# Splitting the layer norm of an attention stage in two, and moving its side work by one step

### Which function is being tuned?

```python
x = _layernorm(x + attn(x, w_qkv, w_out))      # causal softmax attention
x = _layernorm(x + ffn(x, w_up, w_down))       # ternary weights, RMS norm, exact GELU

def _ternary_linear(x, w):
    alpha = jnp.mean(jnp.abs(w))
    w_t = jnp.sign(w) * (jnp.abs(w) > 0.5 * alpha)
    rms = jnp.sqrt(jnp.sum(x * x, -1)) / jnp.sqrt(d)
    return (x / (rms + EPS)) @ w_t.T
```

### Which lines change?

The norm of a row tile is emitted in two parts: the statistics at key step k = 2 of a head pair, the rest (Ln, Exp, normalising, spill) at k = 4; before, all of it was emitted at k = 3. The load of x for row tile ti + 2 is emitted right behind the spill of ti, the first two ahead of chunk 0; before, it was emitted with the projection that uses it. Side work of `pend_end` is emitted from k = 5 on, at odd k where nj > 16, in place of from k = 4 on and even k. `budget` stays (2 items where nj <= 12, else 1). The loop behind the last chunk empties both lists.

```diff
                 def emit_proj_mm_a(cc, tt):
                     ti = 4 * cc + tt
-                    if ti >= 2:
-                        y.wait(("spill", ti - 2))
-                    E.ydma(("xf", ti), xfy[:, ti % 2, :],
-                           x_hbm[128 * ti:128 * ti + 128, :])
                     t.wait(("aTe", ti))
...
                     v.bn_aggr(bns[:, 12:14], bns[:, 0:12])
                     v.mark(("yag", ti))
+                    pend_ln2.append((emit_proj_ln2, cc, tt))
+
+                def emit_proj_ln2(cc, tt):
+                    ti = 4 * cc + tt
                     a.wait(("yag", ti))
...
                     E.ydma(("spill", ti),
                            x1_hbm[128 * ti:128 * ti + 128, :],
                            xfy[:, ti % 2, :])
+                    if ti + 2 < NT:
+                        y.wait(("spill", ti))
+                        E.ydma(("xf", ti + 2), xfy[:, ti % 2, :],
+                               x_hbm[128 * (ti + 2):128 * (ti + 2) + 128,
+                                     :])
...
                     if c == 0:
+                        E.ydma(("xf", 0), xfy[:, 0, :], x_hbm[0:128, :])
+                        E.ydma(("xf", 1), xfy[:, 1, :], x_hbm[128:256, :])
...
-                            if k == 3 and pend_ln:
+                            if k == 2 and pend_ln:
                                 fn, cc2, tt2 = pend_ln.pop(0)
+                                fn(cc2, tt2)
+                            if k == 4 and pend_ln2:
+                                fn, cc2, tt2 = pend_ln2.pop(0)
                                 fn(cc2, tt2)
...
-                            elif p >= 1 and k >= 4 and (k % 2 == 0
+                            elif p >= 1 and k >= 5 and (k % 2 == 1
                                                         or nj <= 16):
                                 drain_end(p - 1,
                                           budget=(2 if nj <= 12 else 1))
...
-                while pend_end or pend_ln:
-                    while pend_ln:
-                        fn, cc2, tt2 = pend_ln.pop(0)
-                        fn(cc2, tt2)
+                while pend_end or pend_ln or pend_ln2:
+                    while pend_ln or pend_ln2:
+                        if pend_ln:
+                            fn, cc2, tt2 = pend_ln.pop(0)
+                            fn(cc2, tt2)
+                        while pend_ln2:
+                            fn, cc2, tt2 = pend_ln2.pop(0)
+                            fn(cc2, tt2)
                     if pend_end:
                         drain_end(99)
```

More of the change, by code:

```diff
@@ L608, in phase2 @@
                 pend_ln = []
+                pend_ln2 = []
                 def drain_in():
```

### Where does the old version spend its time?

One profiled execution on the slowest core, in us unless ns is written; L12 is line 12 of the kernel. 1 busy time (PEld: TensorE's weight loads), 2 busy tenths in 40 slices (PEclk: granted clock), 3 DMA queues, 4 the chain that ended last, 5 costly groups with the idle time before them and its releaser, 6 DMA issues. The chain is left out here.

```text
span 3446.8 us, 52714 instructions; the slowest of 8 cores (3437.5 to 3446.8 us)
## 1 busy us (share of the span) xinstructions
PE 2655.3 (77%) x19808; PEld 1323.4 (38%) x19808; DVE 970.9 (28%) x2483; ACT 1853.7 (54%) x2165; POOL 115.7 (3%) x231
## 2 busy tenths in 40 slices
PE   5995456667777777778777788334599999999998
PEld 2443123333333333334334444122344444444444
DVE  5443344333332322221311111454411111111111
ACT  2453113446576777877887887355433434343443
POOL 0000000000000000000000000000000000000000
PEclk9998667776787888877888755656699999999999
DMA  6666201010100101001000000343311111111111
GB/s 133 158 159 135 34 7 44 19 43 20 41 22 26 38 1 38 26 1 38 26 1 13 20 20 1 116 156 103 93 37 40 47 47 46 31 46 47 46 31 37
DMA packets 54922, 171.26 MB, mean 50 GB/s; under 512 B 6545, under 2 KB 6546, under 8 KB 54674
## 3 DMA queue, kind: packets, MB, share of 16 engines
q1 hardware_dynamic: 37730, 134.33, 12.0%
q0 software_dynamic: 16944, 33.56, 6.9%
HBM read 167.87 MB, written 33.55 MB: 58 GB/s over the span
## 5 line engine op out<-in xcount | busy, mean ns | idle before, releaser
L38 ACT ACTIVATE p_sb<-sc,negC 128x1024 bf16<-128x1024 f32 (+3 forms) x1152 | 1160.3, 1041 | 510.8 <-PE pvB L38 488.6
L38 PE MATMUL sc<-QT,KT 64*128 64x512 bf16 (+3 forms) x2304 | 523.9, 447 | 195.9 <-ACT p_sb L38 191.6
L38 PE MATMUL dwn<-wdnT,hTs 128*128 128x512 bf16 x2048 | 460.5, 381 | 8.7 <-ACT hTs L38 8.7
L38 PE MATMUL upq<-wupT,x1Ts 128*128 128x512 bf16 x2048 | 453.9, 380 | 6.5 <-DVE x1Ts L38 2.0
L38 PE MATMUL pvA<-VS,p_sb 128*128 128x65 bf16 x4224 | 369.8, 213 | 54.5 <-DVE recs L38 23.3
L38 PE MATMUL pvB<-VS,p_sb 128*128 128x65 bf16 x4224 | 371.6, 214 | 39.2 <-DVE attO L38 39.2
L38 PEld LDWEIGHTS pvA<-VS,p_sb 128*128 128x128 bf16 x4224 | 219.2, 106 | 387.8 <-issue 384.3
L38 ACT ACTIVATE h_sb<-upq,r_all 128x512 bf16<-128x512 f32 x256 | 175.2, 685 | 227.5 <-PE upq L38 224.5
L38 PEld LDWEIGHTS upq<-wupT,x1Ts 128*128 128x128 bf16 x2048 | 198.5, 98 | 256.4 <-issue 23.3
L38 PEld LDWEIGHTS dwn<-wdnT,hTs 128*128 128x128 bf16 x2048 | 196.2, 98 | 234.5 <-issue 17.1
L38 PEld LDWEIGHTS sc<-QT,KT 64*128 64x128 bf16 x2304 | 132.1, 96 | 377.8 <-issue 348.4
(11 more groups left out here) (107 smaller groups left out, 1867.8 us busy)
## 6 DMA issues: line engine op xcount, KB each, us to landing
wr<-w_up SPq DMA_DIRECT2D x64, 512.0 KB, 5.0
wr<-w_down SPq DMA_DIRECT2D x64, 512.0 KB, 4.6
xb<-x POOLq DMA_DIRECT2D x64, 256.0 KB, 4.5
xfy<-x SPq DMA_DIRECT2D x32, 512.0 KB, 4.3
x1spill<-xfy SPq DMA_DIRECT2D x32, 512.0 KB, 2.6
x1f<-x1spill SPq DMA_DIRECT2D x32, 512.0 KB, 5.4
out<-outs SPq DMA_DIRECT2D x32, 512.0 KB, 6.3
x1b<-x1spill POOLq DMA_DIRECT2D x32, 256.0 KB, 4.7
```

The costliest lines, as they stand in the source:

```text
L38: getattr(self.real, op)(*args, **kw))
```

### How fast was the old version?

| what | value |
|---|---|
| time, median of 2 runs | 3446.03 us (3444.69 to 3447.37) |
| the profiled execution's own time | 3448.31 us |
| span of its slowest core | 3446.8 us |
| TensorE matmul busy | 2655.3 us (77%) |
| VectorE busy | 970.9 us (28%) |
| ScalarE busy | 1853.7 us (54%) |
| exponentials of stage 2 (ScalarE) | 1160.3 us, 1152 instructions |
| ScalarE idle before them, released by TensorE's pvB | 488.6 us |

### Did it help?

About level: a run takes 0.23% less time than it did.

| | before | after |
|---|---|---|
| median of the runs compared side by side | 3448.84 us (17 runs) | 3443.03 us (18 runs) |
| ratio, 95% interval | | 0.9977, 0.9968 to 0.9985 |
| the profiled execution's own time | 3448.31 us | 3438.15 us |
| span of its slowest core | 3446.8 us | 3436.6 us |
| TensorE / VectorE / ScalarE busy | 2655.3 / 970.9 / 1853.7 us | 2663.8 / 970.0 / 1853.8 us |

The change makes the kernel 0.23% faster, by 0.0023 x 3448 = 7.9 us.

What follows compares the result with a forecast made beforehand. ScalarE's exponentials and TensorE's scores and value products were taken to alternate in the attention stage. Terms -2 (split), -3 (tail) and +4.9 us (exposed chain) gave about 0, put at -1 for small gains: 3445 us, range 3430 to 3457.

Steps and rivals of the forecast that it cites:

- the part of the sum for the chunks: Attention stage without its tail: 2 us saved by the split norm, against 4.9 us lost to side work running exposed.
- The exposed chain: End of the second chunk: last queries' squares, then next chunk's bound, no longer fit three slots and run exposed, costing 4.9 us.
- the shift of the side work in the later chunks: Later chunks: side-work slots move by one step and their number suffices, so no time was put on it.
- 2.0 us is left for 28 norms: Attention stage before the tail: ScalarE's wait for the norm's statistics, the most the split could save, 2.0 us.
- VectorE's waits for the reload hide: Attention stage: VectorE's 49.9 us of waits for x hide; TensorE's 13.0 us in 12 waits are about the sum's length.
- some 3 back: Tail behind the last exponential: reloads leave earlier, no longer behind a later store, returning some 3 of 9.5 us of waits.

### Why was the prediction right, and where it missed?

**The main cause.** The change gained 7.9 us (ratio 0.9977, 0.9968 to 0.9985), mainly because the side work now stands one key step further behind the layer norm, so that TensorE comes later to what VectorE makes behind a norm. With that shift alone the kernel reached 0.9966 (0.9944 to 0.9988), and the eight chunks of the attention stage (512 query rows each; all figures here are means over the cores) took 1731.1 us in place of 1743.1. Two waits of TensorE inside the chunks cover these 12.0 us. For the squares of the next queries, which VectorE makes and TensorE adds up, it waited 63.3 us in place of 71.2, and for the residual sum 21.5 in place of 26.9. That is 13.3 us together; smaller waits grew, and busy time fell by 2.4. In the whole change only the gain at the squares is left, with 65.2 us; the wait for the sum is 27.5 us, no shorter than before. These 6.0 us are the size of the gain of the chunks, 5.7 us. The tail gave 3.0 us more.

The clock gave little in sum. The second head pair of chunk 6 spent less time at 1.2 GHz and took 35.4 us in place of 39.0, but over all chunks TensorE was at 1.2 GHz for 874 us after and 876 before, and busy only 2.4 us less of 1303.

**What the split gave back.** Splitting the norm, with its second half one step later, is a loss. Alone it cost 0.65% (1.0065, 1.0032 to 1.0098). Together with the shift the chunks took 1737.4 us and not 1731.1, and TensorE's waits for the sum and the squares were 27.5 and 65.2 us and not 21.5 and 63.3. ScalarE starts on the norm one exponential later, so spill, reload of x and residual sum come 1.1 us later (12.92 after 11.77 us behind the start of the epilogue), and the transposes of the next queries stand behind that sum in TensorE's order. With the second half put one step earlier in the changed kernel the waits fell to 22.6 and 63.2 us, but the chunks stayed at 1736.5 us, with more time at 1.2 GHz, so what the late half costs the whole change is shown for the waits and not for the time.

**The range and the centre.** The forecast of 3445 us, a gain of 1 us, with a range of 3430 to 3457, held the measured 3443.03 us. By the ratio the gain was 7 us larger than forecast, and that the forecast lies 2 us from the measured median is partly luck: its starting point, 3446 us from two runs, was itself nearly 3 us under the median that the kernel before had in the comparison. What failed is the part of the sum for the chunks: it came to about +2 us and measured -5.7, because two terms were mis-sized. The exposed chain was put at 4.9 us, where chunks 1 and 2 together grew by 1.1, and the shift of the side work in the later chunks was put at nothing, where chunks 3 to 7 fell by 6.8 us. The terms in turn:

- *"2.0 us is left for 28 norms" as the split's saving.* The wait did vanish, from 2.0 to 0 us inside that stretch. The stretch was called seven eighths of the stage; it was 72% of it and held 18 of the 28 norms, and over all 28 the wait was 3.1 us, which changes little. It was read as the whole effect of the split, with nothing said of the chain that hangs on the norm. That ScalarE's wait was never worth much is shown by the whole norm put one step earlier: ScalarE then waited 72.5 us for the statistics, 63 us less for TensorE, and the kernel's ratio was 1.0017.
- *"VectorE's waits for the reload hide", because TensorE's 13.0 us in 12 waits are about the length of the sum itself.* This did not hold. The mean mixed short waits with longer ones in head pair 2, where the transposes waited 2.34 us on average and over 3 us in chunks 1 and 2; the stretch that was read began at 920 us, behind the two chunks with the longest. Over all chunks it was 26.9 us, and the shift alone took 5.4 of them away; in the whole change the split's late half gave them back (27.5 us), so this reading is not what the number missed by.
- *The tail, "some 3 back".* Right: 56.8 to 53.8 us, and 53.0 with the reload moved alone. Each reload now leaves behind its own spill and not behind a later one.
- *The exposed chain, 4.9 us: with three slots in place of four, the bound of the next chunk would be made with nothing beside it.* Right in size (665.50 to 670.58 us, 5.1) and wrong in the sum: chunks 1 and 2 together took 389.0 us after and 387.9 before. With the fourth slot put back the chain was gone, and head pair 0 of chunk 2 took 25.6 us in place of 30.9, but chunk 1 grew by 5.7 us: both chunks took 389.1 us. Work that is moved out of a crowded chunk has to be counted where it leaves as well.
- *"In later chunks slots move by one step and their number suffices", a term of nothing.* True of the number, but this is the step that failed most: the place moved TensorE's waits, as said above, and chunks 3 to 7 took 1293.3 us in place of 1300.1. It also moved the clock. In the second head pair of chunk 6, (1 - granted clock) x 2 x length gives 32.0 us at 1.2 GHz before and about 11 after. The four kernels with side work at even steps from k = 4 all took 39.0 us there, the four with odd steps from k = 5 took 35.0 to 35.4. Before, TensorE was at 2.4 GHz around the second half of a projection and fell to 1.2 GHz in the plain scores and value products behind it, for the last 23.1 us of the pair. Why it held 2.4 GHz for 24.5 us in the other order was not isolated.

In head pairs 3 to 7 of chunk 7, before as after, TensorE was granted 1.2 GHz for some 200 us on end while it was busy for 172.26 of 199.50 us. The Trainium skill, "TensorE: Matmul & The Clock Gate", section "What's actually happening", says: "the default state is throttled, and activity releases the throttle." The two levels that the Trainium skill's table there gives, 1.2 and 2.4 GHz, agree with granted clocks of 0.50 and 0.99 in stretches of this case's traces. But a reader of that sentence would look for an idle engine behind every slow stretch, and this one has an engine busy for 86% of it.

### What carries over to other kernels?

When side work is threaded between the steps of a main loop, draw the whole chain that a piece starts (norm, spill, reload, sum, the next user), and what else stands behind the piece on its engine (the squares here), and count the steps between its start and the first instruction of the bottleneck engine that needs its end; moving the start later costs, moving the user later gains, and doing both by one step gave one wait back and left the other as it was (65.2 for 71.2 us, 27.5 for 26.9). Ask who waits at the user, pair by pair, before a mean wait is called the length of the operation. Test parts of such a change separately: here the best part alone measured 0.9966 where the whole measured 0.9977, though the intervals overlap.

### What did the runs show of the hardware that was not expected?

- The stretches at 1.2 GHz repeat: the second head pair of chunk 6 took 39.0 us on all 8 cores before, and 38.9 to 39.0 on all 8 with the reload, the split or the earlier norm alone. They move with the order of instructions. With the side work at odd steps the cores differ a little, 34.1 to 35.6 us.
- A busy TensorE can stay at 1.2 GHz. From head pair 3 of chunk 7 on, with no side work left for it, it was granted 1.2 GHz to the end of the chunk in both kernels. The window of the kernel before:

```profile
1947.50:2147.00 199.50, 172.26 (x1514) 88.58 (x1512) 20.27 (x95) 167.16 (x165) 0.00 (x0) 0.50 0.04 12
```

These five pairs took 40.7 us each on average. The pair ahead of them, with 16 matmuls of a projection on top of the same work, took 38.6 us, of which 7.9 us at 1.2 GHz.
- A wait of 2.6 us for ScalarE, 28 times over (72.5 us in all), moved the kernel's time by 0.17%, at most 0.32% (5.9 and 11 us): most of it took the place of waits for TensorE. In the two head pairs with a norm that ran at 1.2 GHz throughout it did not, and each took 1.4 us longer on all 8 cores.
